# Routed experts on tokens sorted by expert (23 tiles of fp32 products, indirect DMAs) in place of every expert on every token with gates

**Profiler page.** How to read it: one execution, slowest core, us unless ns; L and a number is a source line. 1 busy time by engine, 2 the same in 40 slices (tenths; PEclk the granted TensorE clock), 3 DMA queues, 4 the chain that set the end, 5 groups by cost and what they waited for, 6 DMA issues and landing times. The chain is left out here.

```text
span 632.1 us, 10024 instructions; the slowest of 8 cores (626.0 to 632.1 us)
## 1 busy us (share of the span) xinstructions
PE 555.3 (88%) x3544; PEld 459.1 (73%) x3544; DVE 461.7 (73%) x1122; ACT 371.7 (59%) x560; POOL 155.7 (25%) x146
## 2 busy tenths in 40 slices
PE   4399987999857998889999987999997959999996
PEld 3298866777636998667888856888876847888884
DVE  3859857777547386869999967676873476988885
ACT  2269525777622575577787834666654318777774
POOL 4686854010042344100000865101000120000000
PEclk9989969999976799798999999999999979999999
DMA  7421201111000000145633000100100001111111
GB/s 181 123 67 39 63 2 33 26 27 36 1 0 1 1 2 2 33 103 137 130 84 111 20 0 17 35 18 22 31 2 1 1 1 52 52 59 41 33 35 34
DMA packets 27943, 26.18 MB, mean 41 GB/s; under 512 B 4095, under 2 KB 21139, under 8 KB 27894
## 3 DMA queue, kind: packets, MB, share of 16 engines
q1 hardware_dynamic: 27894, 25.54, 15.1%
HBM read 21.27 MB, written 0.59 MB: 35 GB/s over the span
## 5 line engine op out<-in xcount | busy, mean ns | idle before, releaser
L668 DVE CUSTOM_DVE_ANT_0 ec_sums<-ec_ps_s,k_within 128x256 f32<-128x256 f32 x128 | 48.3, 421 | 20.9 <-PE ec_ps_s L849 20.4
L1035 ACT ACTIVATE ec_pT<-ec_ps_t 128x512 f32<-128x512 f32 x64 | 38.2, 599 | 31.3 <-PE ec_ps_t L871 30.3
L662 DVE TENSOR_REDUCE b_mx<-b_ps_s 128x2 f32<-128x512 f32 x64 | 43.2, 687 | 18.1 <-PE b_ps_s L849 18.0
L1035 ACT ACTIVATE b_pT<-b_ps_t 128x512 f32<-128x512 f32 x64 | 37.9, 598 | 20.7 <-PE b_ps_t L862 20.0
L432 ACT ACTIVATE f_h<-f_ps_h 128x1024 f32<-128x1024 f32 x36 | 36.8, 1028 | 17.9 <-PE f_ps_h L261 17.9
L432 ACT ACTIVATE d_h<-d_ps_h 128x1024 f32<-128x1024 f32 x36 | 36.6, 1027 | 15.4 <-PE d_ps_h L261 15.4
L442 ACT ACTIVATE d_hh<-d_h 128x1024 fp32r<-128x1024 f32 x36 | 37.2, 1057 | 7.1 <-DVE d_h L487 7.0
L442 ACT ACTIVATE f_hh<-f_h 128x1024 fp32r<-128x1024 f32 x36 | 38.0, 1062 | 5.0 <-DVE f_h L487 4.8
L862 PE MATMUL b_ps_t<-b_qm,b_kz 128*128 128x256 f32 x128 | 36.0, 317 | 3.5 <-DVE b_qm L676 2.2
L496 DVE TENSOR_TENSOR f_hl<-f_h,f_hh 128x1024 fp32r<-128x1024 f32 x32 | 38.8, 1222 | 0.1
L496 DVE TENSOR_TENSOR d_hl<-d_h,d_hh 128x1024 fp32r<-128x1024 f32 x32 | 37.9, 1221 | 0.3
(11 more groups left out here) (545 smaller groups left out, 1726.8 us busy)
## 6 DMA issues: line engine op xcount, KB each, us to landing
k_rawstack<-in_L_ffn_w SPq DMA_DIRECT2D x12, 256.0 KB, 3.5
k_rawstack<-in_L_ffn_routed_up SPq DMA_DIRECT2D x8, 256.0 KB, 2.8
k_rawstack<-in_L_ffn_routed_down SPq DMA_DIRECT2D x8, 256.0 KB, 3.2
d_gates_wide<-gate_rows SPq DMA_DIRECT2D x8, 256.0 KB, 5.2
d_xT<-gate_rows SPq DMA_DIRECT2D x8, 256.0 KB, 3.7
f_gates_wide<-gate_rows SPq DMA_DIRECT2D x8, 256.0 KB, 3.5
f_xT<-gate_rows SPq DMA_DIRECT2D x8, 256.0 KB, 3.4
b_kz<-b_ks SPq DMA_DIRECT2D x28, 64.0 KB, 2.0
```

The costliest lines, as they stand in the source:

```text
L662: ins = dve.tensor_reduce(mx[:, u, :], ps_s[:, head % 2, :, :], AX.X, ALU.max)
L668: ins = dve.tensor_tensor_reduce(sums[:, head % 2, c, :], ps_s[:, head % 2, c, :], dist["within"][:, c, :], 1.0, LOWEST, ALU.add, ALU.max, ...
L1035: act.activation(pT[:, head % (QUADS * HG), :, :], ps_t[:, head % 2, :, :], ACT.Exp, scale=SM_SCALE).then_inc(sem["probs"], 1)
```

**Starting point.**

- median of 3 runs: 634.65 us (634.16 to 634.75)
- profiled execution, span of the slowest core: 632.1 us
- PE busy: 555.3 us (88%), 3544 matmuls
- DVE busy: 461.7 us (73%), 1122 instructions
- ACT busy: 371.7 us (59%), 560
- POOL busy: 155.7 us (25%), 146
- DMA: 26.18 MB, mean 41 GB/s

**Computes.**

```python
def _L1_ffn_ref(x, shared_up, shared_down, routed_up, routed_down, router_w):
    def _expert(x, w_up, w_down):
        h = jax.nn.gelu(jnp.einsum('bsh,hf->bsf', x, w_up), approximate=False)
        return jnp.einsum('bsf,fh->bsh', h, w_down)
    ...
    probs = jax.nn.softmax(jnp.einsum('bsh,he->bse', x, router_w), axis=-1)
    top_k_prob, top_k_idx = jax.lax.top_k(probs, K)
    onehot = jax.nn.one_hot(top_k_idx, E_ROUTED, dtype=x.dtype)
    gates = jnp.einsum('bsk,bske->bse', top_k_prob, onehot)
    for e in range(E_ROUTED):
        y = _expert(x, routed_up[e], routed_down[e])
        routed_out = routed_out + gates[..., e:e + 1] * y
    return shared_out + routed_out + x
```

**Modification.** Both token-choice stages stop running every routed expert on every token. After the router, VectorE and TensorE count the tokens of each expert (a triangular matrix times the choices), give each (token, place) pair a slot in tiles of 128 that belong to one expert (at most 23 tiles: 16 full ones and 7 for the remainders), and find for each slot its token and its home row. The normalized tokens are stored to HBM; for each of the 23 tiles GpSimd gathers 128 rows with an indirect DMA, TensorE transposes them and runs one up and one down product in plain fp32 (no three-way split), with the expert's weights copied by VectorE from an array of all experts at an offset loaded into a register, and GpSimd scatters the rows to HBM with a second indirect DMA. At the end VectorE adds both rows of each token times their gates. The shared expert's first unit runs beside the routing; its second one runs behind the last tile. The routed weights are loaded in one piece at the beginning of stage d and are no longer split; the preparation of the next stage's distances moves ahead of the gathers on GpSimd.

```diff
...
+PLACES = 2
+NT = PLACES * TILES + E - 1
+RT = NT + 1
...
-def token_choice(nc, tag, T, router, S, gate_rows, first_time, pool_late=None, loads=(), store=None, known=0):
-    x, mean, rstd, ident = T["x"], T["mean"], T["rstd"], T["ident"]
-    NE = E + 1
-    NU, SHARED = NE * UNITS, UNITS
+def token_choice(nc, tag, T, router, S, xn_rows, y_rows, first_time, pool_late=None, loads=(), late=None, store=None, known=0):
...
+    GATHER, STAGE, XT, YS = 4, 3, 2, 4
...
-            def widen_gates(r):
-                if r >= 2:
-                    sp.wait_ge(s_gated[0], UNITS * (r - 1))
-                    sp.wait_ge(s_gated[1], UNITS * (r - 1))
-                for i in range(UNITS):
-                    sp.dma_start(wide[r % 2][:, i, :], gate_rows[r:r + 1, i * UW:(i + 1) * UW].to_broadcast([P, UW])).then_inc(s_wide[r % 2][i], 16)
-            if first_time:
-                load_stack(sp, S, 2)
-            sp.wait_ge(s_gT, UNITS)
-            sp.dma_start(gate_rows[:, :], gT[:, :, :].rearrange("e u w -> e (u w)")).then_inc(s_rows, 16)
-            sp.wait_ge(s_rows, 16)
-            for r in range(E):
-                if first_time and 2 <= r and r + 2 < NE:
-                    load_stack(sp, S, r + 2)
-                widen_gates(r)
-                if first_time and r == 1:
-                    load_stack(sp, S, 3)
-                for dst, src, done in loads[4 * (r - 2):4 * (r - 1)] if r >= 2 else ():
+            def load_routed(e):
+                up, down = S["routed_weights"][e]
+                sp.dma_start(S["routed"][:, e, 0, :], up).then_inc(S["s_routed"], 16)
+                sp.dma_start(S["routed"][:, e, 1, :].rearrange("p (c d) -> p c d", c=FC), down).then_inc(S["s_routed"], 16)
+            for dst, src, done in loads:
+                sp.dma_start(dst, src).then_inc(done, 16)
+            for e in range(E // 2 if first_time else 0):
+                load_routed(e)
+            for u in range(UNITS):
+                sp.wait_ge(s_xn, u + 1)
+                sp.dma_start(xn_rows[u * UT * P:(u + 1) * UT * P, :].rearrange("(t p) d -> p t d", p=P), xn[:, tiles(u), :]).then_inc(s_rows, 16)
+            for e in range(E // 2, E if first_time else 0):
+                load_routed(e)
+            if late is not None:
...
+            for b in range(YS):
+                sp.wait_ge(s_ys[b], 16 * len(range(b, NT, YS)))
+            for i in range(UNITS):
+                sp.dma_start(yb[:, tiles(i), :, :].rearrange("p t k d -> p t (k d)"),
+                             y_rows[i * UT * P * PLACES:(i + 1) * UT * P * PLACES, :].rearrange("(t p k) d -> p t (k d)", p=P, k=PLACES)).then_inc(s_yb[i], 16)
...
+            def gather(j):
+                if j >= GATHER:
+                    pool.wait_ge(s_gT, j - GATHER + 1)
+                pool.indirect_dma_start(xg[j % GATHER][:, :], None, xn_rows[:, :], bass.IndirectOffsetOnAxis(source[:, j:j + 1], 0)).then_inc(s_xg[j % GATHER], 16)
+            def scatter(j):
+                pool.wait_ge(s_yst, j + 1)
+                pool.indirect_dma_start(y_rows[:, :], bass.IndirectOffsetOnAxis(home[:, j:j + 1], 0), ys[j % YS][:, :], None).then_inc(s_ys[j % YS], 16)
             for u in range(known, UNITS):
                 layernorm_rstd(pool, T, tmp, s_var, s_rstd, tiles(u), u - known)
             if pool_late:
-                pool.wait_ge(s_gated[1], 1)
                 pool_late(pool)
+            pool.wait_ge(s_rows, 16 * UNITS)
+            pool.wait_ge(s_idx, 1)
+            for j in range(GATHER - 1):
+                gather(j)
+            for j in range(NT):
+                if j + GATHER - 1 < NT:
+                    gather(j + GATHER - 1)
+                scatter(j)
...
-            def up(m):
-                e, i = divmod(m, UNITS)
-                if first_time and i == 0:
-                    pe.wait_ge(S["s_wl"], e + 1)
-                if m < UNITS:
-                    pe.wait_ge(s_xh, m + 1)
-                    pe.wait_ge(s_xl, m + 1)
+            def shared_up(i):
+                if i == 0:
+                    pe.wait_ge(S["s_wl"], 1)
+                else:
+                    pe.wait_ge(s_hr, NT)
+                    pe.wait_ge(s_yst, NT)
...
+            def count_tokens():
+                stack = T["count"]
+                pe.wait_ge(s_both, 1)
+                pe.matmul(ps_cnt[:, :, :], stack[:, 0, :], both[:, :, :], start=True, stop=False, skip_group_check=True)
+                for t in range(TILES):
+                    ins = pe.matmul(ps_cnt[:, t + 1:, :], stack[:, 1, :], both[:, t, :].unsqueeze(1).to_broadcast([P, TILES - t, E]), start=False, stop=t == TILES - 1, skip_group_check=True)
+                ins.then_inc(s_cnt, 1)
+            def number_slots():
+                pe.wait_ge(s_number, 1)
+                for place in range(PLACES):
+                    pe.wait_ge(s_in_tile, place + 1)
+                    for t in range(TILES):
+                        k = place * TILES + t
+                        ins = pe.matmul(ps_no, in_tile[:, k, :], number[:, k, :, :], start=k == 0, stop=k == PLACES * TILES - 1)
+                ins.then_inc(s_no, 1)
+            def turn_rows(j):
+                pe.wait_ge(s_xg[j % GATHER], 16 * (j // GATHER + 1))
+                if j >= 2:
+                    pe.wait_ge(s_xgT, j - 1)
+                pe.transpose(ps_g[:, j % 2, 0:P], xg[j % GATHER][:, :], ident[:, :]).then_inc(s_gT, 1)
+            def up(j):
+                pe.wait_ge(s_xgT, j + 1)
+                pe.wait_ge(s_stage, j + 1)
+                if j >= 2:
+                    pe.wait_ge(s_hr, j - 1)
+                for c in range(FC):
+                    ins = pe.matmul(ps_h[:, j % 2, c * P:(c + 1) * P], stage[j % STAGE][:, 0, c * P:(c + 1) * P], xgT[j % XT][:, :], start=True, stop=True)
+                ins.then_inc(s_hup, 1)
+            def down(j):
+                pe.wait_ge(s_hr, j + 1)
+                if j >= 2:
+                    pe.wait_ge(s_yst, j - 1)
+                for c in range(FC):
+                    ins = pe.matmul(ps_h[:, 2 + j % 2, 0:D], hr[j % 2][:, c * P:(c + 1) * P], stage[j % STAGE][:, 1, c * D:(c + 1) * D], start=c == 0, stop=c == FC - 1)
+                ins.then_inc(s_yr, 1)
...
+            shared_up(0)
+            count_tokens()
+            shared_down(0)
+            number_slots()
+            turn_rows(0)
+            for j in range(NT + 1):
+                if j < NT:
+                    up(j)
+                if j + 1 < NT:
+                    turn_rows(j + 1)
+                if j:
+                    down(j - 1)
+                if j == 1:
+                    turn_back(0)
+            shared_up(1)
+            shared_down(1)
+            turn_back(1)
...
+            def routed_gelu(j):
+                act.wait_ge(s_hup, j + 1)
+                if j >= 2:
+                    act.wait_ge(s_yr, j - 1)
+                act.activation(hr[j % 2][:, :], ps_h[:, j % 2, :], ACT.Gelu).then_inc(s_hr, 1)
+            def store_routed(j):
+                act.wait_ge(s_yr, j + 1)
+                if j >= YS:
+                    act.wait_ge(s_ys[j % YS], 16 * (j // YS))
+                act.activation(ys[j % YS][:, :], ps_h[:, 2 + j % 2, 0:D], ACT.Copy).then_inc(s_yst, 1)
...
+            for j in range(NT + 1):
+                if j < NT:
+                    routed_gelu(j)
+                if j:
+                    store_routed(j - 1)
+            gelu(1)
+            round_h(1)
+            store_shared(1)
...
+            def place_tokens():
+                if first_time:
+                    dve.wait_ge(S["s_route"], 16)
+                dve.wait_ge(s_cnt, 1)
+                total = ps_cnt[:, TILES, :]
+                chain(dve.tensor_tensor(full[:, :, :], bcast(total, TILES), route_[:, ROUTE["full"]].unsqueeze(1).to_broadcast([P, E, TILES]), ALU.is_gt))
+                chain(dve.tensor_reduce(count[:, :], full[:, :, :], AX.X, ALU.add))
...
+                chain(dve.tensor_reduce(pos[:, 0, :], hot[:, :, :, :].rearrange("p k t e -> p (k t) e"), AX.X, ALU.max))
+                dve.tensor_scalar(pos[:, 1, :], pos[:, 0, :], P - 1, None, ALU.bitwise_and)
+                chain(dve.tensor_scalar(pos[:, 2, :], pos[:, 0, :], -P, None, ALU.bitwise_and))
+                chain(dve.tensor_tensor(of_tile[:, :, :], route_[:, ROUTE["first"]].unsqueeze(1).to_broadcast([P, PLACES * TILES, RT]), bcast(pos[:, 2, :], RT), ALU.is_equal))
+                numbers = route_[:, ROUTE["numbers"]].rearrange("p (k c) -> p k c", c=2)
+                for c in range(2):
+                    ins = dve.tensor_tensor(number[:, :, c, :], of_tile[:, :, :], bcast(numbers[:, :, c], RT), ALU.mult)
+                ins.then_inc(s_number, 1)
+                for place in range(PLACES):
+                    ks = slice(place * TILES, (place + 1) * TILES)
```

(152 more changed lines are left out.)

160 lines of the change are left out of this document (84 added, 76 removed).

**Estimate beforehand.** TensorE bounded the old stages; GpSimd and VectorE were to pace the new tiles. Per stage 30 + 62 + 20 = 112 us against 118, so 5.5 us less each, 11 us for both: 624 us, range 596 to 656.

**Outcome.** The edit cost 4.4% of the run time.

The changed kernel took 662.98 us (median of 4 runs), the kernel before 634.4 us on the same chip: ratio 1.0437, 95% interval 1.0413 to 1.0462, so 4.4% slower. The forecast was 624 us. The profiled execution has a span of 660.8 us on its slowest core.

What follows compares the result with a forecast made beforehand.

Steps and rivals of the forecast that it cites:

- 30 us to the first routed product: Start of each token-choice stage: longer routing chain, numbering, indices and first gather, 30 us where old gates came about 15 us in.
- 23 tiles of 2.7 us: Routed tiles of each token-choice stage: GpSimd and VectorE both need 2.3 to 3 us per tile, 2.7 taken, 62 us.
- a tail of 20 us: End of each token-choice stage: second shared unit without the gate, plus 16 combining operations and the hand-over, 20 us.
- the loading of the first stage's weights at no cost: Stage d: loading 4.2 MB of routed weights at about 143 GB/s takes 29 us, about as long as the routing, costing little.
- the rival: Tiles: indirect DMA holds GpSimd 1.7 us instead of 1.3, tile 3.4 us, kernel near 656 us; slower overall given 0.35.

**Why the prediction was wrong.**

The prediction said 624 us, faster; the kernel took 662.98 us, 4.4% slower than 634.4. It split each token-choice stage into three terms, 30 us to the first routed product, 23 tiles of 2.7 us and a tail of 20 us, 112 us in all against 118 before. The first of the two stages (d) took 136.7 us and the second (f) 128.5. Two steps failed: the price of a tile, and the loading of the first stage's weights at no cost.

**The main cause: the loop through the gather buffers.** The first step that failed is the one that priced a tile by how long GpSimd and VectorE are busy with it ("both need 2.3 to 3 us; I take 2.7"). The tile took 3.35 us (77 us from the first routed product to the shared unit behind the tiles, over 23), 15 us more per stage than the 62 forecast, while TensorE (PE) was busy 69%, GpSimd (POOL) 56% and VectorE (DVE) 29% of that time. With four gather buffers the gather of tile j+4 is issued behind the scatter of tile j; the scatter waits for tile j's rows, and TensorE makes those behind the turning (the transposition of the gathered rows) of tile j+2. From one turning to the next but one the trace shows about 0.3 us of turning, 0.9 of down products, 0.3 of store, 0.3 of hand-over, 1.25 of scatter issue, and 2.9 from the gather's issue to the turning: 5.9 us for two tiles, and 6.7 on the mean. The price is a latency divided by a lookahead, and the prediction had neither in its sum. Runs that changed only the number of gather buffers show it: with three buffers the kernel took 811.7 us (6.6 us per tile, part of it TensorE's lower clock), with four 663.0 (3.34), with five 650.7 (2.7 to 3.2), with eight 643.1 (2.45 to 2.5 on the faster cores, 2.9 to 3.0 on the slower ones). The missing lookahead is worth 20 of the 28.6 us by which the change made the kernel slower. It is not all: with eight buffers the kernel is still 1.6% slower than the kernel before (interval 1.1 to 2.0%).

**The tile's size was in the rival, its reason was not.** The strongest way to the other side was given as 3.4 us per tile and 656 us, because an indirect DMA would hold GpSimd for 1.7 us. It holds it for 0.97 us and 0.27 to the next one, less than the 1.3 assumed, and the two together, 2.5 us per tile, become the bound only with more buffers. That the rival's time came near the measured one is luck. The two indirect DMAs of stage f in the list of groups:

```profile
L364 POOL DMA_INDIRECT y_rows<-f_ys,f_home x23 | 24.0, 1043 | 29.0 <-ACT f_ys L517 25.0
...
L360 POOL DMA_INDIRECT f_xg<-xn_rows,f_source x23 | 23.3, 1012 | 28.8 <-DVE f_source L607 22.9
```

The Trainium skill, page "Perfetto Trace Analysis", section "DMA Instruction — SWDGE (GPSIMD)", says that the reported end of such an instruction is the end of descriptor generation and not of the transfer. The trace agrees: the row of the gather issued at 602.77 us is 0.97 us long, and its rows are used at 605.62. A reader who takes the row for the cost sees a third of the latency.

**The weights of stage d.** The prediction had their loading (29 us at 143 GB/s) end about when the routing ends, "so it costs little". The loading was not slower than forecast, it began late: from the first issue at 268.16 us to the first weight copy at 293.65 it took 25.5 us, but the stage had begun at 254.2, and the queue was held for 11.41 us by the issue of one small load ahead of the weights. The first routed product of stage d came 41.2 us after the stage's start, in stage f 29.6. The first gather, issued at 284.1 us among the weights' packets, was turned 8.8 us later. With one expert's weights loaded instead of eight the gather took 2.9 us and the kernel 655.8 us. So 7 of the 28.6 us are the weights' traffic. With eight buffers besides, the same edit brings about 6 us on the four cores of one die, and for the slowest core 2 us (641.0 against 643.1), which is within the spread. What the held queue costs by itself was not tried; it also delayed the tables of the distances, whose preparation GpSimd began at 274.54 us, ahead of the first gather.

**Right in size.** Stage f's first routed product came 29.6 us after its start (30 forecast). TensorE's share of a tile is 2.4 us at full clock (16 records of the up and down products, as each fp32 product shows as two, and one turning). The tail of stage f was 21.9 us, from the second shared unit's first product at 638.95 us to the end at 660.8 (20 forecast); part of it is the clock, as the down products follow at 0.43 us each (records of 0.63 us), where the up products ahead of them came at 0.23, after TensorE had waited 3.4 us for h. The copy of one tile's weights took 0.69 to 0.72 us, less than the 1.22 allowed.

**What stays open.** With the loop widened, the four cores of one die finish 10 to 23 us after the other four at about the same granted clock. With eight buffers these are cores 0 to 3 (in the profiled execution 636.6 against 619.5 us, medians of four cores), with five it is cores 4 to 7. With eight or five buffers ScalarE (ACT) and VectorE of each of the slower cores have together 12 to 26 waits, 2 us on the mean and up to 5.7, for something that the profile puts down to no engine of the core; the faster four have none. The kernel before has none on any core, the changed kernel at most two on a core. With eight buffers and one expert's weights the cores without such waits ended at 609 to 616 us (profiled execution), below the 634.4 of the kernel before, and the others at 627 to 639. So these waits are, as far as the runs show, what is left between 641 us and a gain; what brings them was not tried.

**What to carry to other kernels.**

Price a pipelined stage by two numbers, the busiest engine's time and the lap of each ring of waits divided by the items that the ring lets run ahead. Count the items from the program's order of instructions, not from the number of buffers: here four buffers gave two tiles, because the gather stood behind an older tile's scatter on GpSimd, and that tile's down products behind a newer tile's turning on TensorE. When work is cut to a fraction and every engine falls below 70%, look at the pair of waits that name each other.

A bulk load placed "under" a latency-bound phase delays the small transfers of that phase too, not only itself. Check when its queue lets it start, and not only how long it takes: here it was 14 us after the stage's start.

**What the hardware showed that was not expected.**

**GpSimd is slow beside a busy VectorE, and its plain copies do it as well.** The preparation of the next stage's distances is the same program in both kernels. It took 23.4 us on GpSimd in the kernel before, while VectorE was 83% busy (350 to 374 us), and 9.1 us in the changed kernel, where VectorE waited for most of it. Two of its instructions, in the timeline of the kernel before:

```profile
352.30 2.19 POOL L1111 TENSOR_SCALAR k_rawaug<-k_one,k_neg 1x16 f32<-1x16 f32 x1
...
365.35 4.03 POOL L1119 TENSOR_SCALAR k_within<-k_rawtab,k_neg 128x128 f32<-128x128 f32 x2
```

and the same two after:

```profile
276.82 0.28 POOL L1254 TENSOR_SCALAR k_rawaug<-k_one,k_neg 1x16 f32<-1x16 f32 x1
...
280.28 1.34 POOL L1262 TENSOR_SCALAR k_within<-k_rawtab,k_neg 128x128 f32<-128x128 f32 x2
```

ScalarE and TensorE are also busier in the kernel before, so this alone does not single out VectorE. The kernel that loads one expert's weights does better: two weight copies fall on the second instruction, and it takes 2.17 us instead of 1.34. The surplus of 0.83 us is most of the 1.04 us that the copies still ran:

```profile
278.72 1.49 DVE L613 COPY d_stage<-k_routed 128x1024 f32 x2 [0.76 <-issue]
279.17 2.17 POOL L1260 TENSOR_SCALAR k_within<-k_rawtab,k_neg 128x128 f32<-128x128 f32 x2
```

An indirect DMA's issue beside a weight copy that began just before it shows it once more:

```profile
584.62 0.69 DVE L615 COPY f_stage<-k_routed 128x1024 f32 x1 [1.35 <-PE f_ps_h L462]
584.66 1.51 POOL L364 DMA_INDIRECT y_rows<-f_ys,f_home  x1 [0.27 <-issue]
```

The scatter's issue takes 1.51 us instead of 0.97; the surplus of 0.54 us is nearly the rest of the copy. The Trainium skill, page "SBUF — State Buffer", section "Who interferes with whom", says that a VectorE copy in a two-port mode and GpSimd exclude each other for the whole instruction, the later one waiting. The trace agrees in this place. Where the copy comes second it is less clear: at 601.69 us a copy starts 0.17 us after a scatter's issue, and both keep their lengths (0.69 and 0.99 us). The effect on the median issue is small (0.97 us), since most issues start beside no running copy.
